# A two-layer transformer block on one core: reciprocals two slots later, the transposes of the maxima behind one k tile, and their rows sent by GpSimd instead of SyncE

### Which function is being tuned?

```python
x = x + attn0(layernorm(x))     # softmax(q k^T / 4) v, then an output product, with biases
x = x + layernorm(x) @ W.T + bias                  # W = scales * (codes - 128)
x = x + attn1(layernorm(x))     # rotary q and k, causal mask, softmax
x = x + ei_mlp(layernorm(x))    # three products with weights of +1 and -1, relu between them
```

### What does the change do?

In three places. The reciprocals of quad v are taken in slot 4v + 10 and stored in slot 4v + 11, where it was 4v + 8 and 4v + 9; the last quad, the two before it and one other (QUADS - 9) keep their slots. In every third slot of a quad, the transposes of the next quad's maxima follow the first k tile of the slot's dense work, where they stood ahead of fillers and of all dense work; if the dense work is a transpose unit (T) the maxima's transposes go ahead of it, behind the fillers. The two DMAs that place the rows of maxima are issued by GpSimd at the end of its slot, where SyncE issued them.

```diff
-SUMS_AT = {4 * v + (5 if v == QUADS - 1 else 7): v for v in range(QUADS)}
-RECS_AT = {4 * v + (6 if v == QUADS - 1 else 8): v for v in range(QUADS)}
-RECS_OUT_AT = {4 * v + (7 if v == QUADS - 1 else 9): v for v in range(QUADS)}
+def sums_slots(v):
+    if v == QUADS - 1:
+        return 5, 6, 7
+    return (7, 8, 9) if v == QUADS - 9 or v > QUADS - 4 else (7, 10, 11)
+SUMS_AT, RECS_AT, RECS_OUT_AT = ({4 * v + sums_slots(v)[i]: v for v in range(QUADS)} for i in range(3))
...
 # SyncE
-                def place_max(v):
-                    sp.wait_ge(max_copied, v + 1)
-                    for odd in range(2):
-                        at = HALF * odd + QK_ROWS
-                        sp.dma_start(q_rows[at:at + PARTS, v % 3, :, :].bitcast(F32),
-                                     max_rows[odd * 4:odd * 4 + 4, :].bitcast(F32)).then_inc(max_in, 16)
...
-                    if s % QT == 2 and 0 <= s + 2 < STEPS:
-                        place_max((s + 2) // QT)
...
 # GpSimd
+                def place_max(v):
+                    pool.wait_ge(max_copied, v + 1)
+                    for odd in range(2):
+                        at = HALF * odd + QK_ROWS
+                        pool.dma_start(q_rows[at:at + PARTS, v % 3, :, :].bitcast(F32),
+                                       max_rows[odd * 4:odd * 4 + 4, :].bitcast(F32)).then_inc(max_in, 16)
...
                     if s in PIECE_AT and PIECES[PIECE_AT[s]][0] != "qkv":
                         piece(PIECE_AT[s])
+                    if s % QT == 2 and 0 <= s + 2 < STEPS:
+                        place_max((s + 2) // QT)
...
 # TensorE
-                    if s % QT == 2 and 0 <= s + 2 < STEPS:
-                        max_transpose((s + 2) // QT)
                     if s in FILL_AT:
                         filler(*FILL_AT[s])
+                    turn = s % QT == 2 and 0 <= s + 2 < STEPS
                     for idx, begin, end in CHUNKS[s]:
-                        dense(UNITS[idx], begin, end)
+                        if turn and UNITS[idx].kind != "T":
+                            dense(UNITS[idx], begin, begin + 1)
+                            begin = begin + 1
+                        if turn:
+                            max_transpose((s + 2) // QT)
+                            turn = False
+                        if begin < end:
+                            dense(UNITS[idx], begin, end)
+                    if turn:
+                        max_transpose((s + 2) // QT)
```

### Where does the old version spend its time?

One profiled execution on the slowest core, in us unless ns is written; L12 is line 12 of the kernel. 1 busy time (PEld: TensorE's weight loads), 2 busy tenths in 40 slices (PEclk: granted clock), 3 DMA queues, 4 the chain that ended last, 5 costly groups with the idle time before them and its releaser, 6 DMA issues.

```text
span 1277.9 us, 20200 instructions
## 1 busy us (share of the span) xinstructions
PE 1203.8 (94%) x6929; PEld 672.9 (53%) x6929; DVE 943.8 (74%) x1476; ACT 656.1 (51%) x1273; POOL 413.1 (32%) x586
## 2 busy tenths in 40 slices
PE   6999999999999999999999998999989999979978
PEld 5545555555545445454455554555545555545546
DVE  5675767667977778777688878998878698667333
ACT  3165655655655555556455444544435645635513
POOL 1142622013421243113421344454353533433310
PEclk9999999999999999999899999999989999989989
DMA  6746557476335653255433556444573363442220
GB/s 213 234 139 205 148 164 200 130 240 172 96 84 132 184 152 85 60 160 173 129 97 74 145 161 188 95 116 130 156 203 78 102 168 70 118 119 68 78 83 33
DMA packets 136592, 171.92 MB, mean 135 GB/s; under 512 B 31124, under 2 KB 61460, under 8 KB 136492
## 3 DMA queue, kind: packets, MB, share of 16 engines
q1 hardware_dynamic: 136492, 170.64, 48.2%
HBM read 92.94 MB, written 76.55 MB: 133 GB/s over the span
## 4 chain that ended last, share of the span: by engine, by line
PE 70%; DVE 13%; DMA 6%; issue 5%; ACT 2%; SPq 2%; POOL 1%; DVEq 0%; ACTq 0%
PE st L1225 12%; PE o L1242 11%; PE d L77 8%; PE d L78 7%; PE d L79 7%; PE s L1207 6%; DVE row_max L894 5%; DMA sums<-sums_dram 3%; PE s L1252 2%; DVE s L892 2%; PE s L77 2%; PE s L78 2%; PE s L79 2%; PE d L1284 1%; PE s L1326 1%
## 5 line engine op out<-in xcount | busy, mean ns | idle before, releaser
L1099 ACT ACTIVATE probs<-st 128x512 f32<-128x512 f32 (+1 forms) x768 | 405.1, 582 | 316.2 <-PE st L1225 315.3
L894 DVE TENSOR_REDUCE row_max<-s 128x2 f32<-128x1024 f32 (+3 forms) x512 | 517.6, 1019 | 57.3 <-PE s L1207 47.8
L1225 PE MATMUL st<-q_rows,k_rows 50*128 50x512 f32 (+3 forms) x1024 | 324.5, 415 | 10.2 <-DMA q_rows<-max_rows 5.0
L1207 PE MATMUL s<-k_rows,q_rows 48*128 48x512 f32 (+3 forms) x1024 | 293.7, 403 | 11.6 <-DVE row_max L894 11.0
L1225 PEld LDWEIGHTS st<-q_rows,k_rows 50*128 50x128 f32 x1024 | 145.3, 185 | 251.1 <-ACT probs L1099 166.8
L1242 PE MATMUL o<-probs,v_all 128*17 128x512 f32 (+3 forms) x2048 | 229.2, 519 | 0.7 <-POOL probs L834 0.6
L892 DVE TENSOR_TENSOR s<-s,const 128x256 f32<-128x256 f32 x256 | 108.6, 424 | 60.9 <-PE s L1207 60.4
L1207 PEld LDWEIGHTS s<-k_rows,q_rows 48*128 48x128 f32 x1024 | 136.9, 186 | 19.7 <-DVE row_max L894 15.0
L77 PE MATMUL d<-w_hi,xT_hi 128*128 128x512 f32 x216 | 93.2, 431 | 10.3 <-DVE xT_lo L1009 9.0
L833 POOL TENSOR_TENSOR gate<-zeros 128x1 f32<-128x1 f32 x128 | 25.8, 201 | 232.5 <-ACT probs L1099 154.2
L1092 ACT ACTIVATE probs<-st 128x256 f32<-128x256 f32 (+1 forms) x128 | 58.1, 487 | 79.7 <-issue 40.5
(11 more groups left out here) (172 smaller groups left out, 1742.8 us busy)
## 6 DMA issues: line engine op xcount, KB each, us to landing
q_rows<-qk_parts SPq DMA_DIRECT2D x128, 192.0 KB, 3.7
k_rows<-qk_parts SPq DMA_DIRECT2D x128, 192.0 KB, 4.6
qk_parts<-stage_hi SPq DMA_DIRECT2D x32, 512.0 KB, 2.8
qk_parts<-stage_lo SPq DMA_DIRECT2D x64, 256.0 KB, 3.6
att_dram<-o_rows SPq DMA_DIRECT2D x64, 256.0 KB, 2.8
qk_parts<-stage_hi SPq DMA_DIRECT2D x64, 256.0 KB, 3.6
xa<-in_L_attn_x SPq DMA_DIRECT2D x32, 256.0 KB, 4.5
tmp<-att_dram SPq DMA_DIRECT2D x31, 256.0 KB
```

Source lines behind the costliest of these rows:

```text
L894: dve.reduce_max(row_max[:, v % 2, qt, heads], scores(layer, i)[:, :, 0:n], AX_X)\
L1099: act.activation(probs[:, i % 2, h, q0:T], st_bank[h % 2][:, q0:T], ACT.Exp, scale=SCALE)\
L1207: mm = pe.matmul(scores(layer, i)[:, place, 0:n], q_rows[at:at + QK_ROWS, v % 3, pair, qt * P:(qt + 1) * P], k_rows[at:at + QK_ROWS, v % 3 ...
L1225: pe.matmul(st_bank[h % 2][:, into], k_rows[at:at + MAX_ROWS, v % 3, h // 2, k * P:(k + 1) * P], q_rows[at:at + MAX_ROWS, v % 3, h // 2, q ...
```

### What were the times without the change?

| | |
|---|---|
| median of 3 runs | 1282.03 us (1277.76 to 1285.85) |
| the profiled execution's own time | 1279.69 us |
| its span | 1277.9 us |
| TensorE matmuls busy | 1203.8 us (94%) |
| VectorE busy | 943.8 us (74%) |
| ScalarE busy | 656.1 us (51%) |
| GpSimd busy | 413.1 us (32%) |
| the chain that ended last | TensorE 70%, VectorE 13%, DMA 6% (of it sums<-sums_dram 3%), issue 5%, ScalarE 2%, SyncE's queue 2%, GpSimd 1% |

### What was predicted before the run?

TensorE was taken as nearly always busy (94% of the span) where quads change, with short waits between engines deciding the loss. Savings of 7 + 9 + 3 less 9 took 10 us off 1282: 1272 us, range 1254 to 1293.

### Faster or slower?

Change in run time: +5.3%.

With the change the kernel takes 1346.24 us (median of 4 runs, 1343.4 to 1351.89) against 1279.89 us before (4 runs): a ratio of 1.0527, with a 95% interval of 1.0495 to 1.0558. It is about 66 us slower. The profiled execution has a span of 1341.6 us, 63.7 us more than before.

What follows compares the result with a forecast made beforehand.

Steps and rivals of the forecast that it cites:

- the price of GpSimd's start: Transfers of the rows of maxima: begun by GpSimd they need 1 us more; some 15 quads lose about 0.6 us, 9 us in all.
- transposes that take 0.7 us of the slack: Way of the maxima: later transposes take about 0.7 us of the 5.02 us from issue to tile in a layer 1 dense slot.
- A queue of their own saves 3 us: Rows of maxima: if other transfers of the same queue delayed them (5.0 us of TensorE waits), their own queue may save 3 us.
- GpSimd's own order: GpSimd's slot: it comes to the issue behind masks, products and low parts, and must prepare the transfers itself; not priced separately.
- By the Trainium skill: Start of transfers: GpSimd's path takes about 1 us to the first byte, SyncE's about 0.6; no run so far showed it.
- Reciprocals two slots later (7 us): VectorE's 34.3 us wait for sums mostly ends; 7 of TensorE's 11.0 us before score tiles with late maxima are saved.
- transposes behind a k tile (9 us): Transposes of maxima: dense work ahead hides most of each 0.6 us wait for a reduction, saving 9 of 15.3 us.
- The strongest way to the other side: GpSimd's start 2 us dearer, layer 1's 32 quads about 1 us short: 19 us saved, 35 lost, 1298 us; slower overall 0.19.

### Why was the prediction wrong?

The prediction was 1272 us in a range of 1254 to 1293; the kernel took 1346.24 us, outside the range and on the other side.

**The main cause.** The rows of maxima are a small transfer on a path with little slack (in one quad of layer 0 before, they landed 2.70 us behind the issue and their tile came after 3.02). Since GpSimd begins them, they start later and land late among the large transfers of SyncE. With SyncE's issue put back and all else kept, the kernel took 1277.49 us (0.9985 of before, 0.9954 to 1.0015) and TensorE waited 8.9 us for the rows in place of 59.6. With GpSimd's issue as the only change, it took 1323.07 us. That the landing is late by the company it is in, is shown by letting SyncE send nothing until the rows have landed: the mean from issue to landing fell from 3.74 to 2.69 us, TensorE's wait to 10.8 us, the time to 1314.45 us. That is 32 of the 66 us lost. The 37 us between this kernel and the one with SyncE's issue stay open; there SyncE stood until the landing and sent everything else later.

**The step that failed: the price of GpSimd's start.** The prediction took a start that costs 1 us more, with 15 quads losing 0.6 us each, 9 us in all. It had no term for what SyncE's other transfers do to the rows once they are in another queue. From the copy's end to the landing the mean grew from 2.85 to 4.48 us, which is 1.6 us (0.6 of it before the issue, 1.0 behind it), but it isn't spread evenly: most landings in layer 0 cost nothing and the worst quads lose 4 to 9.5 us. TensorE's waits for the rows grew by 54.6 us, to 24 waits of 2.5 us on average. I compared the slack with the usual landing where the unusual ones decide. The other step on this path, transposes that take 0.7 us of the slack, was about right: 0.56 us in layer 1.

**A queue of their own saves 3 us.** This had the wrong sign. In SyncE's one order the rows stood ahead of the loads that follow and landed after 2.75 us on average. In a queue of their own they meet them: in the kernel after they took 2.61 us in the 26 quads in which SyncE issued nothing in the next 1.3 us, and 4.52 us in the other 38. Sent by ScalarE, through a hardware queue and at once behind the copy, they still took 3.38 us to land on average, and the kernel 1309.62 us. This split is read from the traces, and the run that held SyncE until the landing agrees with it; holding SyncE only until the copy, and so not behind the issue, gave 3.77 us and 1339.91 us.

**GpSimd's own order** was named in the prediction, as work that GpSimd does first, but had no price of its own. It is real and the smaller part: placed ahead of its products and biases, the transfers started 0.36 us behind the copy in place of 0.74, and the kernel took 1327.35 us, 19 us less.

**By the Trainium skill**, page "DMA: Bandwidth & Descriptors", section "Latency and other measured facts", GpSimd's path takes about 1 us to the first byte and SyncE's 0.6. In one quiet quad of this case the first packet of GpSimd's transfer moved 1.18 us behind its issue and that of SyncE's 1.32 us, so no such difference is seen here, and it isn't what was lost.

**Reciprocals two slots later (7 us) and transposes behind a k tile (9 us).** The waits fell as forecast, but the time that they should give did not come. With these two parts alone VectorE's wait for the sums fell from 34.3 us to 1.7, TensorE's for late maxima from 11.0 to 0.4 and its transposes' from 15.3 to 4.1, and the time did not move (1277.49 us, 0.9985 of before). The 21.8 us that TensorE was spared came back, above all as waits for k rows (6.0 us), for the rows of maxima (3.9 more), for the copy of the maxima (2.2), and as dense tiles waiting for their bank; its idle time was 75.8 us against 74.1. Removing what ended a wait last uncovered what ended second.

**The clock** was not in the sum. After waits of some us TensorE ran at half clock for a while, 99.0 us in all against 44.4 before, and the same matmuls were busy 18.8 us longer, 30% of the growth of the span. The other 44.9 us are idle time.

**The strongest way to the other side**, a start 2 us dearer that ends at 1298 us, named GpSimd and the slack. It gave the 32 quads of layer 1 1 us each, where the waits came to 40.9 us; it gave layer 0 3 us, where four stalled quads cost 18.6 us; it took off 19 us of savings that did not come; and it left out the clock.

### What carries over to other kernels?

A place in one queue protects a transfer from what that queue sends behind it: before a small urgent transfer is moved to another engine, look at what the old queue sends right behind that place, since that is what it will meet (4.52 us to land here with something behind it, 2.61 without). Compare the slack with the spread of landings in the busy stretches, not with the median; and count a wait on TensorE above its length, as the clock may fall behind it (here 18.8 us of slower matmuls beside 44.9 us of idle time). A sum of removed waits is an upper bound until the wait that ended second is known.

### What did the runs show of the hardware?

With SyncE held until the rows had landed, GpSimd's transfers were no slower than SyncE's own before: issues of 0.57 us against 0.68, both transfers of a quad landed after 2.46 us (median) against 2.65. They are made differently, though. The DMA queues of the kernel after, packets, MB, share:

```profile
q1 hardware_dynamic: 135724, 169.59, 45.4%
q0 software_dynamic: 4096, 1.07, 0.5%
```

These are 32 packets for each of 128 transfers, where SyncE's took 6 (136,492 less 135,724, over 128), and GpSimd's raised their semaphore 2048 times, 16 a transfer, against 384, 3 a transfer. By the Trainium skill, page "DMA: Bandwidth & Descriptors", section "Why a DMA increments its semaphore by 16 and not by 1", a transfer of GpSimd's is told by all 16 DMA engines whatever its shape; the trace agrees with its 16 updates. Then one full engine is enough to delay it, which may be why it landed later on average than ScalarE's (3.74 against 3.38 us); this is only argued, as no run changed it alone, and with GpSimd's issue placed earlier in its slot the difference shrinks to 3.46 against 3.38 us.
